# Half of a mask load and a load of constant rows are issued later in a two-layer cross-attention kernel

## The edit

The mask row is loaded in two halves, one for each group, each with a semaphore of its own. The first half keeps its place among the inputs. The second half and the rows are issued by SyncE after the mask's additive pieces are sent to DRAM and before the first stack of keys. VectorE waits for the mask's half of its own group.

```diff
-        wk_in, w_in, rows_in, mk_in, mask_in = sem("wk_in"), sem("w_in"), sem("rows_in"), sem("mk_in"), sem("mask_in")
+        wk_in, w_in, rows_in, mask_in = sem("wk_in"), sem("w_in"), sem("rows_in"), sem("mask_in")
+        mk_in = [sem(f"mk_in{g}") for g in range(GROUPS)]
...
+            def load_mask(g):
+                sp.dma_start(mk[:, g * GT:(g + 1) * GT], mask[g * 2 * PAIRS:(g + 1) * 2 * PAIRS, :].rearrange(
+                    "(o b) s -> o (b s)", o=1).to_broadcast([P, GT])).then_inc(mk_in[g], 16)
+
             load_ctx(0)
             load_x(0)
             sp.dma_start(w_sb[:, 0:D], w_all[:, 0:D]).then_inc(wk_in, 16)
             load_ctx(1)
             load_x(1)
             sp.dma_start(m_nat[:, :], mask).then_inc(mask_in, 16)
-            sp.dma_start(mk[:, :], mask.rearrange("(o b) s -> o (b s)", o=1).to_broadcast([P, T])).then_inc(mk_in, 16)
+            load_mask(0)
             sp.dma_start(w_sb[:, D:4 * D + 2], w_all[:, D:4 * D + 2]).then_inc(w_in, 16)
-            sp.dma_start(row_sb[:, :, :].rearrange("p r d -> p (r d)"),
-                         rows.rearrange("(o r) -> o r", o=1).to_broadcast([P, 5 * D])).then_inc(rows_in, 16)
...
             sp.wait_ge(bias_ready, 1)
             sp.dma_start(c_dram.rearrange("c (b s) -> b c s", s=S), c_pc[:, :, :]).then_inc(c_saved, 16)
+            load_mask(1)
+            sp.dma_start(row_sb[:, :, :].rearrange("p r d -> p (r d)"),
+                         rows.rearrange("(o r) -> o r", o=1).to_broadcast([P, 5 * D])).then_inc(rows_in, 16)
             for slot in (0, 2, 5, 1, 3):
                 stack_k(0, slot)
...
             def k_masked(g):
-                if g == 0:
-                    dve.wait_ge(mk_in, 16)
+                dve.wait_ge(mk_in[g], 16)
                 dve.wait_ge(k_done, g + 1)
```

## The computation

```python
# layer 0: query x [128, 64, 128], key = value = ctx [128, 64, 128]
Q_phi, K_phi = elu(query), elu(key)
KV = einsum('bnd,bne->bde', K_phi, value)
Z = 1.0 / (einsum('bnd,bd->bn', Q_phi, K_phi.sum(axis=1)) + 1e-6)
attn = einsum('bnd,bde->bne', Q_phi, KV) * Z[..., None]
x1 = layer_norm(query + attn) * gamma + beta
# layer 1: target x1, context ctx, mask [128, 64]
q, k, v = x1 @ wq, ctx @ wk, ctx @ wv          # 16 heads of 8
scores = einsum('bqhd,bkhd->bhqk', q, k) / sqrt(8)
scores = scores * m - (1.0 - m) * 1e10          # m: mask over the keys
out = einsum('bhqk,bkhd->bqhd', softmax(scores), v) @ wo + bo
result = layer_norm(out + x1) * ln_gamma + ln_beta
```

## Baseline

| | us |
|---|---|
| median of 3 runs | 72.53 |
| the runs | 72.26, 72.53, 85.07 |
| the profiled execution's own time | 72.81 |
| its span, slowest core (core 7) | 71.3 |
| spans of the eight cores | 67.0 to 71.3 |
| TensorE busy | 56.1 (79%) |
| VectorE busy | 44.9 (63%) |
| ScalarE busy | 28.9 (41%) |
| GpSimd busy | 30.5 (43%) |

### Its profile

One profiled execution on the slowest core, in us unless ns is written; L12 is line 12 of the kernel. 1 busy time (PEld: TensorE's weight loads), 2 busy tenths in 40 slices (PEclk: granted clock), 3 DMA queues, 4 the chain that ended last, 5 costly groups with the idle time before them and its releaser, 6 DMA issues.

```text
span 71.3 us, 2778 instructions; the slowest of 8 cores (67.0 to 71.3 us)
## 1 busy us (share of the span) xinstructions
PE 56.1 (79%) x990; PEld 36.8 (52%) x990; DVE 44.9 (63%) x142; ACT 28.9 (41%) x59; POOL 30.5 (43%) x62
## 2 busy tenths in 40 slices
PE   1979659898099999595958929999999998987400
PEld 0336147662083963352344716939696776965100
DVE  3987636697970589887298307373489817485760
ACT  4976315909064552004447142160627066060100
POOL 3993000595468072617919900211020582828430
PEclk9999999999985699999999999559999999999975
DMA  0579796202644489900047400000000003020202
GB/s 0 147 156 231 197 245 238 73 17 78 181 130 130 130 248 255 216 16 14 9 146 208 102 3 0 14 0 9 9 9 9 5 0 86 2 82 1 72 1 74
DMA packets 7835, 6.31 MB, mean 89 GB/s; under 512 B 990, under 2 KB 7518, under 8 KB 7822
## 3 DMA queue, kind: packets, MB, share of 16 engines
q1 hardware_dynamic: 7246, 5.62, 29.9%
q10 hardware_dynamic: 576, 0.52, 2.5%
HBM read 2.27 MB, written 0.53 MB: 39 GB/s over the span
## 4 chain that ended last, share of the span: by engine, by line
PE 47%; DMA 20%; DVE 9%; issue 7%; ACT 5%; SPq 5%; POOL 1%; ACTq 1%; POOLq 1%; DVEq 1%
PE bank L374 11%; DMA q_st<-q_pc 10%; DMA c_sb<-in_ctx 10%; PE bank L398 8%; PE bank L356 6%; PE bank L314 4%; PE bank L391 3%; PE bank L282 3%; PE bank L331 3%; PE bank L380 2%; ACT p_t L523 2%; ACT q_pc L509 2%; PE bank L290 2%; PE bank L308 2%; SPq L208 2%
## 5 line engine op out<-in xcount | busy, mean ns | idle before, releaser
L398 PE MATMUL bank<-warm 128*128 128x512 bf16 x62 | 18.6, 421 | 1.6 <-DVE warm L575 1.6
L523 ACT ACTIVATE p_t<-bank 128x512 f32<-128x512 f32 x16 | 8.7, 594 | 13.1 <-PE bank L356 13.1
L684 DVE TENSOR_REDUCE nmax<-bank 128x8 f32<-128x512 f32 x16 | 10.4, 686 | 5.2 <-PE bank L331 5.1
L374 PE MATMUL bank<-v_bd,p_t 128*64 128x18 f32 x256 | 9.1, 214 | 0.6 <-ACT p_t L523 0.4
L374 PEld LDWEIGHTS bank<-v_bd,p_t 128*64 128x64 f32 x256 | 8.4, 140 | 1.9 <-issue 1.4
L848 POOL TENSOR_TENSOR rs<-ve,minus_half 128x2 f32<-128x2 f32 (+1 forms) x9 | 6.1, 677 | 6.7 <-DVE ve L724 4.1
L858 POOL CAST m_pc<-nmax 128x16 bf16<-128x16 f32 x8 | 1.9, 236 | 16.4 <-DVE nmax L684 16.4
L398 PEld LDWEIGHTS bank<-warm 128*128 128x128 bf16 x62 | 5.3, 103 | 6.0 <-issue 2.7
L331 PE MATMUL bank<-k_st,q_st 64*64 64x64 bf16 x256 | 4.0, 200 | 2.9 <-DMA q_st<-q_pc 2.3
L356 PE MATMUL bank<-q_st,k_st 64*64 64x64 bf16 x256 | 5.9, 199 | 0.2 <-DMA q_st<-m_t 0.2
L691 DVE RECIPROCAL rden<-bank 128x16 f32<-128x16 f32 x8 | 2.0, 255 | 6.0 <-PE bank L374 6.0
(11 more groups left out here) (79 smaller groups left out, 100.4 us busy)
## 6 DMA issues: line engine op xcount, KB each, us to landing
k_st<-k_pc SPq DMA_DIRECT2D x12, 128.0 KB, 2.8
q_st<-q_pc SPq DMA_DIRECT2D x8, 128.0 KB, 2.9
c_sb<-in_ctx SPq DMA_DIRECT2D x2, 256.0 KB, 5.2
x_sb<-in_x SPq DMA_DIRECT2D x2, 256.0 KB, 5.5
mk<-in_mask SPq DMA_DIRECT2D x1, 512.0 KB, 7.4
q_st<-q_pc ACTq DMA_DIRECT2D x4, 128.0 KB, 2.9
out<-out_sb SPq DMA_DIRECT2D x3, 128.0 KB, 2.1
row_sb<-in_rows SPq DMA_DIRECT2D x1, 320.0 KB, 7.8
```

Of the source, the lines that this page charges most:

```text
L374: last = mm(o_ps[t % 2][q, c:c + 2 * (HD + 1)], p_t[t % P_BUFS][:, hp, q], v_bd[:, hp, 2 * t + b, :, :].rearrange("p a d -> p (a d)"), sta ...
L398: mm(ps[:, :], warm[:, 0:P], warm[:, :], start=True, stop=True)
L523: nc.scalar.activation(p_t[t % P_BUFS][:, h, :].rearrange("p h t -> p (h t)"), s_k[half][:, :], ACT.Exp).then_inc(p_ready, 1)
L684: v.tensor_reduce(nmax[t % NMAX_BUFS][:, half * HP:(half + 1) * HP], s_q[half][:, :].rearrange("p (h k) -> p h k", k=S), axis=AX.X, op=ALU ...
```

## A guess before measuring

The prediction took the kernel as bound first by the loads, then by the way to the query stacks: 72.53 - 0.5 (opening) + 0.2 (issue slots and backlog) = 72.2 us, between 71.3 and 73.4.

## Timing with the edit

Change in run time: +3.5%.

| | before | changed |
|---|---|---|
| median | 72.88 us (6 runs) | 76.44 us (6 runs) |
| ratio | 1 | 1.035, 95% interval [1.025, 1.046] |
| profiled execution's own time | 72.81 us | 74.92 us |
| its slowest core | 71.3 us (core 7) | 73.4 us (core 1) |

A forecast was written before the change was run, and what follows sets the result against it.

The forecast's parts named there:

- The opening gains 0.5 us: Wait for the second context load: with mask half and rows out of the opening traffic, 0.5 us won on the path.
- 0.35 MB of later data: Opening: data travelling beside everything up to the second x load, worth 1.5 us at most, nothing if DMA engines were merely ahead.
- SyncE has 0.96 us of slack for 0.85 us of issues: Between SyncE's last key issue (22.95 us) and the first query piece (23.91 us): slack against two added issues, 0.85 us.
- slots and backlog together: Under the query stacks: 0.2 us charged for the added issue slots and the backlog of late loads.
- The 576 KB fit into a quiet stretch: Slices 8 and 9: the late loads meet a nearly idle stretch, at 17 and 78 GB/s.
- the strongest way to end slower: 576 KB before key stacks, mask rows, first query pieces: query stacks 1.5 us later, no front gain, 74.0 us; over 2% slower: 0.13.
- Both late loads in time for their own readers: Second mask half wanted at 19.84 us, rows at 22.73 us; issued at 15.3 us, both likely in time.

## Afterwards

### Why the prediction was wrong

The prediction said 72.2 us, no change, in a range of 71.3 to 73.4 us. Measured were 76.44 us at the median and a ratio of 1.035 [1.025, 1.046].

**Main cause.** The two moved loads, 576 KB, stand where SyncE's queue should take the key stacks, and they are still travelling while the stacks want the DMA engines; the last query piece lands later, and the first scores of the softmax layer start later. Their two issues, 0.85 us, add a part of their own: alone they made a core's median span 0.65 us longer. With both loads added at that place and nothing taken from the opening, the kernel took 75.81 us beside 73.52 us of the kernel before, and a core's median span went from 69.75 to 72.90 us. With both issued ahead of the wait for the mask's pieces it went to 69.35 us, and the time from the second context transposition to the first scores was 19.69 us against 19.65 us of the kernel before; in the changed kernel it was 20.96 us.

**The opening gains 0.5 us: no such gain shows.** The prediction read 0.35 MB of later data moved beside the second context load and credited a third of their 1.5 us (at its 200 GB/s they make 1.75 us). Over the eight cores the second context transposition started at 8.90 us on average before and at 8.78 us after. Over three profiles with the full opening the mean is 8.72 us; over four whose opening lacks both loads it is 8.60 us, and the nine profiles scatter from 8.14 to 9.17 us. The 8.14 us are from the kernel with both loads issued ahead of the wait for the mask's pieces, so a gain of some tenths is not excluded; 0.5 us on the path is not seen.

**SyncE has 0.96 us of slack for 0.85 us of issues: on most cores it has none.** The 0.96 us was read on core 7 alone. On five of the eight cores of the kernel before, the last key issue ended 0.09 to 0.20 us before the first query issue. On core 0, whose key issues end at 21.00 + 1.92 = 22.92 us, it stood so (start us, us):

```profile
21.00 1.92 SPq L204 DMA_DIRECT2D k_st<-k_pc  x3
21.02 1.10 PE L314 MATMUL bank<-x_t,w_q 128*128 128x512 f32 x2
...
23.01 2.69 SPq L208 DMA_DIRECT2D q_st<-q_pc  x4
```

The slack of core 7 came from a slower TensorE. There the granted clock was at 1.2 GHz from 20.9 to 24.3 us, and the same two matmuls, which make the queries, took twice as long, so the first query piece was late and SyncE waited for it:

```profile
21.12 2.04 PE L314 MATMUL bank<-x_t,w_q 128*128 128x512 f32 x2
```

The three cores with 0.92 us of slack or more are the three whose clock was down there (0.92, 0.96 and 1.68 us). In the changed kernel it was one core, again the only one with slack. On the other cores the time from the second context transposition to the issue of the last query piece grew from 15.59 to 16.38 us, 0.79 us for two issues of 0.85 us together. With two tiny loads at that place and nothing moved, the first scores came 0.86 us later after the context, and a core's median span was 0.65 us longer over all runs; the times were 73.40 and 73.66 us beside 73.52 us. The prediction charged 0.2 us for slots and backlog together.

**The 576 KB fit into a quiet stretch: they did not.** The prediction looked at slices 8 and 9 (17 and 78 GB/s), but the stacks begin in that same stretch, and in the changed kernel the DMA engines stay 90% busy or more from slice 10 to 15. From the issue of the last query piece to the first scores the mean rose from 3.68 to 4.51 us, on the slowest core from 3.3 to 5.9 us; with two tiny loads in their place it was 3.92 us, with both loads added 5.88 us. The bytes do it without the slots: with both loads issued by ScalarE in a gap of its own, the kernel took 1.052 [1.039, 1.066] times the time before. The page "DMA: Bandwidth & Descriptors" of the Trainium skill, section "Issuing engines are not separate DMA queues", says that transfers issued by the scalar, sync or gpsimd engine run on the same 16 DMA engines and interleave; this run agrees, as another queue gave no relief. In that run the 6 KB of mask pieces, issued after the loads, landed in 6.2 us on average instead of 2.4. Section "Queues, rings and completion order" of the same page of the Trainium skill says that a DMA engine's semaphore write lands only after every earlier write of that engine, across its queues. That would give such a delay; no run here separates it from plain contention.

**What the strongest way to end slower had right, and what it left out.** It named this mechanism, at 1.5 us and 74.0 us, with 0.13 for slower by over 2%. The mean over the cores of the interval from the context to the first scores grew by 1.30 us (19.65 to 20.96), on the slowest cores by 2.32 us (19.67 to 21.99). What it left out is TensorE's clock. Where the idle stretch ahead of the first scores was long, the granted clock then was at 1.2 GHz for a stretch, from within the idleness or shortly after it. In the changed kernel these were the three cores with 3.56, 3.74 and 4.41 us of idleness, and none of the other five, which had 0.96 to 3.24 us. Over all nine profiles, from the first scores to the end took 42.07 us on the 23 cores whose clock fell there and not again ahead of the tail, and 40.68 us on the 41 cores whose clock fell at neither. The 1.4 us are a comparison of cores, not an experiment: eight more filling matmuls did not remove the fall (three cores again) and gave 76.45 against 73.52 us.

On the slowest cores of the two profiles the sum closes: context 0.48 us earlier, from there to the first scores 2.32 us more, from there to the end 0.27 us more, together the 2.1 us between 71.3 and 73.4. The tail grew so little there because the slowest core before had a fallen clock of its own, later on.

**Both late loads in time for their own readers:** with little to spare. In the profile of the changed kernel VectorE waited for the mask's second half on two cores of eight, for 0.21 and 0.14 us, and GpSimd's sum of two of the rows waited on none. With more fill behind it the same program waited for the mask's half on six cores, up to 1.90 us, and on that core the wait delayed the query pieces; with the mask's half alone late a wait of 0.99 us did so on one core. Copies that nothing reads slowed the kernel just as well, so such waits are not the main cause, but they can add to it on a single core.

**What stays open.** How the loss divides between the two issues and the 576 KB is known only in part. In the changed kernel the first scores came 1.30 us later after the context, with two tiny loads 0.86 us, with both loads added 2.55 us, and with both issued by ScalarE 2.26 us, from one profile each. The parts do not add up from the halves. The rows alone late moved a core's median span by 0.10 us, the mask's half alone by 0.60 us, both together by more than 2 us (71.90 us over all runs of the changed kernel, 69.55 us in the profile of the kernel before; these two were not timed side by side with the halves). That the cost begins once the late bytes no longer fit beside the stacks is the reading these spans favour; a single run of each half (73.78 against 73.44 us, 74.54 against 71.80 us) can't confirm it.

### What to carry to other kernels

A load that nobody needs soon is not free in a quiet-looking stretch if small transfers on the critical path start right behind it: look at what is issued next, and count the bytes of the whole stretch until the dependent work starts. Read the slack of an issuing engine on every core, for on eight cores the slowest one moves; here 0.96 us on one core stood for 0.1 to 0.2 us on five, and it was there only because that core's TensorE was at its lower clock. If such a load is to be moved at all, move it to just behind the opening, where its issue is over before the engine that issues it is needed and most of its bytes have moved before the stacks begin; here the rows still landed 1.9 to 3.6 us after the first stack was issued, and no loss showed.

### What the runs showed of the hardware that I had not expected

- A second queue gave no relief: with the two loads on ScalarE's queue, SyncE's key stacks took 4.24 us to land on average against 2.96 us, and a 6 KB store 6.2 us against 2.4 us.
- Taking 576 KB from behind a load in the opening hardly brought that load in sooner (8.78 against 8.90 us; 8.60 us over four profiles against 8.72 us over three), though 0.35 MB of later data had travelled beside it.
- A longer wait of TensorE went with a lower clock behind it: 25 cores of the nine profiles had the lower clock around the first scores, with 2.14 to 5.66 us of idleness ahead of them; the 47 others had 0.28 to 3.24 us.
- A fallen clock can look like slack elsewhere: on the three cores of the kernel before that were at 1.2 GHz while the queries were made, SyncE waited 0.92 to 1.68 us for the first query piece; on the other five 0.09 to 0.20 us.
